# One maximum over two PSUM banks at a time, and a new order of SyncE's transfers in the eighth pair

## The chip, the cores and the metric

The kernel runs on one core of a Trainium2 chip. The metric is the device time of one execution in microseconds; before the change it is 1773.67 us, the median of three runs (1772.9 to 1773.98).

## The reference

A transformer block in fp32, for 8 sequences of 256 rows and 128 channels, with a context of 1601 rows and 96 channels for each:

```
h = layernorm(x, g1, b1);  x = attention(h, h,    wq1, wk1, wv1, wo1, bo1) + x
h = layernorm(x, g2, b2);  x = attention(h, cond, wq2, wk2, wv2, wo2, bo2) + x
h = layernorm(x, g3, b3);  a, gate = split(h @ w_ff1 + b_ff1);  out = (a * gelu(gate)) @ w_ff2 + b_ff2 + x
attention: 16 heads of 64; softmax(q k^T / 8) v; then @ wo + bo
```

The change lies in the second attention (the stage CROSS): 16 heads x 256 queries against 1601 context rows, for each of the 8 sequences.

## The kernel before

Values are split into a high part in fp32r and a low part, the rest; a product of two such values is made of two or three matmuls. The program has a self-attention stage (up to about 350 us), the cross-attention stage (up to about 1730 us) and a feed-forward. Every engine has its own program and meets the others at semaphores only.

The cross stage goes over 8 sequences (batches) and in each over 8 pairs of heads (hp 0 to 7; g is the pair's number over all, 0 to 63). The body of a pair has 13 steps, one for each tile of 128 context rows (CT = 13). `plan` (L353) writes down for each step what is done beside the main work, and TensorE, ScalarE and VectorE walk through the same list.

The main work of step t:

- TensorE makes the scores of tile t + 3 (L1674, four matmuls of 256 columns), then what the plan has for the step, then the values of tile t (L1700, L1701, L1703, three matmuls of 512 columns; for the last tile L1690 and L1694). The score bank of a tile must have been read by the exponentials of the tile three before.
- ScalarE makes the exponentials of tile t + 2 twice, in fp32 and in fp32r (L922, L923).
- VectorE makes the low part of tile t + 1 (`p_lo`, L1225), and after it what the plan has.

The plan's further work, all for pairs to come: the queries of the pair two ahead (step 0: matmuls L1613 to L1615, ScalarE's copy `q_hi`, VectorE's `q_lo` L1190), the row maxima of the pair two ahead, the outputs (step 2), scaling (step 3), z transposes (step 4 of hp 5), the differences' products with the keys (`kap`, L1425, at steps 5 to 8, at 4 to 7 for hp 7 and the first pairs), the query rest (step 10, L1437) and context transposes (hp 3).

Row maxima: softmax needs a bound of the scores in each of 512 rows (2 heads x 256). For each of 4 groups of 128 rows TensorE multiplies with the context in 4 parts, so 16 products a pair of 402 or 400 columns (`MXW`, `MX0`). Each goes to one of two PSUM banks in turn (`mx_ps`), and VectorE reduces each by itself (L1206) to one value. Product n may start when `mx_read` says that product n - 2 was reduced (L1628). After the sixteenth a last small reduction (L1216) gives the negated maximum `negm`, which SyncE puts into a row that the scores are seeded with. The 16 products are spread over steps 1 to 12, one or two a step (`share`). The maxima of pairs 1 to 3 are made by a list of their own (`CATCH_UP`) in the bodies of pairs 0 and 1.

Seeds: before the scores of a pair's first three tiles, VectorE or ScalarE copies the spread maxima into their PSUM banks (`seed_scores`, L1031 on VectorE, at steps 9 and 11 for most pairs).

SyncE issues the transfers in one order (`mrows`, L577 on): `row`, `spread_row`, `spread_rest`, `kap_rows(0)`, the last tile's row of `p_lo` (L609, which L1694 waits for, semaphore `prow_in`), `kap_rows(1)`. In the eighth pair of a batch (`new`) the next batch's differences come in as well, `d_rows` 0 to 3, each two transfers; 0 goes after `spread_row`, 1 and 2 before the last tile's row, 3 after it.

Of the kernel before, what the change touches and what calls it, by code (L numbers as in the profile page):

```python
# [34 lines left out]
F32 = mybir.dt.float32  # L35
F32R = mybir.dt.float32r
ACT = mybir.ActivationFunctionType
ALU = mybir.AluOpType
AX = mybir.AxisListType

P = 128
# [32 lines left out]
def count(value):  # L74

    return max(value, 0) if isinstance(value, int) else value
# [40 lines left out]
def build(nc, x, ctx, w, out):  # L117
# [4 lines left out]
    SKP = CT * P  # L122
    QROWS = P - DC

    MXW = [402, 400, 400, 400]
    MX0 = [0, 402, 802, 1202]
    assert MX0[-1] + MXW[-1] == sh.SK + sh.SK % 2

    SELF = Stage("self", QT, [P] * QT, P, P, P, 4, 4, 2)
    CROSS = Stage("cross", CT, [P] * CT, sh.CLAST, DC + 1, DC, 2, 4, 16)  # L130
    STAGES = (SELF, CROSS)

    with ExitStack() as stack:
# [52 lines left out]
        mxp = sb("mxp", [P, 4, 4, 4])  # L186
# [21 lines left out]

        mb = [t.rearrange("p a q c -> p (a q c)").bitcast(F32) for t in (zn_hi, zn_lo)]
        FAN = 8  # L210
        PLAIN = 2
        SEED_LIGHT, SEED_HEAVY = ("dve", "act", "dve"), ("dve", "act", "act")
        HEAVY = (4, 5, 6)
# [8 lines left out]
        ct32 = wt.rearrange("p a c d -> p (a c d)")[0:DC, SKP:SKP + CT_A * P]  # L222
        ct32_end = sb("ct32_end", [DC, (CT - CT_A) * P])

        banks = [stack.enter_context(nc.psum_tensor(f"bank{i}", [P, 512], F32)) for i in range(8)]
        s_ps = banks[0:3]
        u_ps = banks[3]
        mx_ps = banks[4:6]
# [86 lines left out]
        def mx_count(st, pr):  # L315

            return pr.g * st.mx_groups
# [35 lines left out]
        def plan(st, pr, last):  # L353

            steps = [[] for _ in range(st.nt)]
            nxt = pr.next(st.ahead, last)
            prep = needs_prep(st, pr, last)
            first = isinstance(pr.b, int) and pr.b == 0  # L360
            if st is SELF:
                before = pr.next(st.ahead - 1, last)
                if before:

                    steps[0].append(("mx", (before, range(1, 2))))
                if nxt:
                    steps[0].append(("q", (nxt, q_bank[st])))
                if first and pr.hp == 0:
                    steps[0] += [("b", 0), ("b", 1)]
                    steps[1].append(("wt1", 5))  # L370
                if first and pr.hp == 1:
                    steps[0] += [("b", 2), ("b", 3)]
                steps[0].append(("scale", 2))
                if nxt:
                    steps[1].append(("mx", (nxt, range(0, 1))))
                if prep:
                    steps[1].append(("z", None))
                if (pr.b, pr.hp) in SELF_PREP:
                    steps[1].append(SELF_PREP[pr.b, pr.hp])
                if last:  # L380
                    if pr.hp == 3:
                        steps[1].append(("cq", (C0, prep_ps)))
                    if pr.hp == 5:
                        steps[1].append(("qr", (C0, o_ps)))
                    for t in range(st.nt):
                        if (pr.hp, t) in C0_SHARES:
                            steps[t].append(("cmx", (C0, C0_SHARES[pr.hp, t])))
                steps[1].append(("out", None))
                return steps, nxt
            n0, n1 = 1, CT  # L390
            catching = first and pr.hp < len(CATCH_UP)
            if catching:
                for k in range(CT):
                    steps[k] += caught_up(pr.hp, k)
            if nxt:
                steps[6 if catching and pr.hp == 0 else 0].append(("q", (nxt, q_bank[st])))
                if not catching:
                    for k in range(n0, n1):
                        steps[k].append(("mx", (nxt, share(k - n0, n1 - n0))))
            steps[2].append(("out", None))  # L400
            steps[3].append(("scale", 1))
            if first:
                for k in range(CT):
                    if (pr.hp, k) in CROSS_FIRST:
                        steps[k].append(CROSS_FIRST[pr.hp, k])
            after = pr.next(1, last)
            if after:
                for k in range(4):
                    steps[(1 if pr.g == 0 else 4 if pr.g < 3 or pr.hp == NP_ - 1 else 5) + k].append(("kap", (after, k)))
            if pr.g == 0:  # L410
                steps[5].append(("qr", (after, m_ps)))
            if nxt:
                steps[10].append(("qr", (nxt, m_ps)))
            if prep:
                steps[4].append(("z", None))
            if pr.hp == PREP and not last:
                for k in range(4):
                    steps[5 + 2 * k].append(("prep", k))
            if last and pr.hp == NP_ - 2:
                steps[10].append(("w1", 0))  # L420
                steps[12].append(("w1", 1))
            if last and pr.hp == NP_ - 1:
                steps[5].append(("ffz", 0))
                steps[8].append(("ffz", 1))
            return steps, nxt

        def share(k, n):

            return range(16 * k // n, 16 * (k + 1) // n)
# [95 lines left out]
        def mrows(sp, st):  # L525
# [42 lines left out]
            def d_rows(b, n, parts=(x_old, x_new)):  # L568

                sp.wait_ge(dhi_done, 4 * b + n + 1)  # L570
                if b > 0:
                    sp.wait_ge(s["scores_ready"], (b * NP_ - 1) * CT + DGROUPS[n][-1] + 1)
                src = dk_hi[0:DC, dcols(n)].bitcast(F32).rearrange("p (o c) -> p o c", o=1).to_broadcast([DC, 2, dwidth(n)])
                for dst in parts:
                    sp.dma_start(dst[0:DC, :, dcols(n)].bitcast(F32), src).then_inc(d_in[n], 16)

            def body(pr, last):  # L577
                if st is CROSS:
# [6 lines left out]
                        spread_row(after)  # L585
                    if new:
                        d_rows(pr.b + 1, 0)
                    if spread:
                        spread_rest(after)
                    if pr.hp == 0 and pr.b > 0:  # L590
# [3 lines left out]
                    if pr.hp == 0 and not last:  # L594
# [3 lines left out]
                        if pr.b == 0:  # L598
                            sp.wait_ge(d_ready, 4)
                        load_context(sp, pr.b + 1)  # L600
                    if new:
                        d_rows(pr.b + 1, 1)
                    if after and pr.g == 0:
                        row(after)
                    if new:
                        d_rows(pr.b + 1, 2)
                    k = st.slot(pr.hp, CT - 1)
                    sp.wait_ge(s["exp_done"], (pr.g + 1) * CT)
                    sp.dma_start(p_lo[sh.CLAST:sh.CLAST + LEFT, k, :].bitcast(F32),  # L609
                                 p_hi[TWICE:sh.CLAST, k, :].bitcast(F32)).then_inc(s["prow_in"], 16)  # L610
                    if new:
                        d_rows(pr.b + 1, 3)
                    if after:
                        kap_rows(after, 1)
# [403 lines left out]
        def _(dve):  # L1018
# [168 lines left out]
            def queries(st, pr, bank):  # L1187
# [2 lines left out]
                v.tensor_tensor(out=q_lo[0:st.qrows, k, :], in0=bank[0:st.qrows, :],  # L1190
                                in1=q_hi[0:st.qrows, k, :].bitcast(F32), op=ALU.subtract).then_inc(s["qlo_done"], 1)

            def maxima(st, pr, groups, mx=None):
                s, k = S[st.name], pr.hp % st.nq
                mx = mx or mx_banks[st]
                for n in groups:
                    dve.wait_ge(s["mx_ready"], mx_count(st, pr) + n + 1)
                    if n == 0:

# [708 lines left out]
```

## Time and profile before

| | |
|---|---|
| median of 3 runs | 1773.67 us |
| profiled execution | 1774.35 us, span 1772.4 us |
| TensorE matmul busy | 1742.3 us, 98% |
| VectorE busy | 1496.6 us, 84% |
| ScalarE busy | 1497.6 us, 84% |
| GpSimd busy | 435.4 us, 25% |
| mean granted TensorE clock | 0.997 |
| reductions L1206 | 1024, 558.2 us |
| low parts L1225 | 960, 687.4 us |

The busy time of an engine is the time in which one of its instructions runs by the profile. Matmuls overlap, and so do the ends and starts of VectorE's and ScalarE's instructions: the distance of two starts says what an instruction takes of its engine, its duration when its result is there. PEld is the loading of a matmul's weights, which runs beside the matmul ahead.

### The profile page before, as it was taken

Reading aid. Unit: us, or ns where it says so; the run is one execution under the profiler, and the core shown is the slowest. Engines: PE = TensorE matmul, PEld = TensorE weight load, DVE = VectorE, ACT = ScalarE, POOL = GpSimd, SP = SyncE. Lnnn points to the kernel's source line nnn. Section 1 sums busy time; section 2 is a strip of 40 time slices with the busy share of each in tenths; the row PEclk is TensorE's granted clock in tenths of the full one; section 3 lists DMA queues with packets and bytes.
Section 4 is the critical chain, followed back from the end, with each engine's and each line's share of the span. In section 5 each row is a group of like instructions: output and inputs, shape, how many; then the busy total and the mean of one; then the engine's idle time right before and its main releaser. Section 6 shows DMA issues by size and latency. Waiting matters only on the chain.

```text
span 1772.4 us, 32568 instructions
## 1 busy us (share of the span) xinstructions
PE 1742.3 (98%) x10560; PEld 1504.9 (85%) x10560; DVE 1496.6 (84%) x3007; ACT 1497.6 (84%) x3250; POOL 435.4 (25%) x487
## 2 busy tenths in 40 slices
PE   8999999999999999999999999999999999999999
PEld 7888888878888888888888888888888888888877
DVE  5777777778898989889989889998999899889974
ACT  3688888868898999889988988998999899988893
POOL 0343333321230224023202311241223022301101
PEclk9999999999999999999999999999999999999999
DMA  4100020032335223533443353235323532352320
GB/s 121 13 2 1 3 41 2 2 91 44 55 56 125 52 52 63 117 54 57 89 93 58 55 109 68 52 57 111 77 52 55 128 55 52 53 110 52 55 48 25
DMA packets 147175, 106.46 MB, mean 60 GB/s; under 512 B 102144, under 2 KB 115328, under 8 KB 147008
## 3 DMA queue, kind: packets, MB, share of 16 engines
q1 hardware_dynamic: 146592, 104.24, 30.6%
q8 instruction: 88, 1.44, 0.3%
q14 instruction: 79, 0.65, 0.1%
q10 hardware_dynamic: 416, 0.13, 0.0%
HBM read 11.08 MB, written 1.05 MB: 7 GB/s over the span
## 4 chain that ended last, share of the span: by engine, by line
PE 84%; DVE 7%; DMA 3%; ACT 2%; SPq 2%; issue 1%; ACTq 0%; DVEq 0%
PE bank L1674 19%; PE bank L1700 10%; PE bank L1703 10%; PE bank L1701 10%; PE bank L1636 9%; PE bank L1592 6%; DVE mxp L1206 3%; DVE p_lo L1225 2%; PE bank L1425 2%; PE bank L1615 2%; PE bank L1613 2%; PE bank L1614 2%; PE bank L1632 2%; PE bank L1653 2%; PE bank L1654 2%; PE bank L1655 2%
## 5 line engine op out<-in xcount | busy, mean ns | idle before, releaser
L1225 DVE TENSOR_TENSOR p_lo<-p,p_hi 128x512 fp32r<-128x512 f32 (+1 forms) x960 | 687.4, 717 | 20.4 <-ACT p_hi L923 19.7
L1206 DVE TENSOR_REDUCE mxp<-bank 128x1 f32<-128x400 f32 (+1 forms) x1024 | 558.2, 566 | 67.7 <-PE bank L1636 60.3
L922 ACT ACTIVATE p<-bank 128x512 f32<-128x512 f32 x960 | 587.4, 612 | 17.4 <-PE bank L1674 12.6
L923 ACT ACTIVATE p_hi<-bank 128x512 fp32r<-128x512 f32 x960 | 595.4, 620 | 0.0
L1636 PE MATMUL bank<-ct_hi,q_hi 96*128 96x400 f32 (+1 forms) x1024 | 325.7, 357 | 3.8 <-DVE mxp L1206 2.6
L781 POOL TENSOR_TENSOR o_sum<-o_sb,o_sum 128x256 f32<-128x256 f32 x112 | 89.3, 797 | 934.2 <-ACT o_sb L889 934.2
L1700 PE MATMUL bank<-p_hi,cn_hi 128*97 128x512 f32 x768 | 313.2, 408 | 0.4 <-ACT u_sb L832 0.4
L1703 PE MATMUL bank<-p_lo,cn_hi 128*97 128x512 f32 x768 | 303.4, 395 | 0.2 <-DVE p_lo L1225 0.2
L1701 PE MATMUL bank<-p_hi,cn_lo 128*97 128x512 f32 x768 | 302.5, 394 | 0.0
L1674 PE MATMUL bank<-q_hi,a_both 128*128 128x256 f32 x832 | 234.5, 282 | 3.3 <-DMA x_new<-wt 3.1
L1674 PE MATMUL bank<-q_lo,a_both 128*128 128x256 f32 x832 | 234.5, 282 | 0.0
L1674 PE MATMUL bank<-q_hi,x_new 128*128 128x256 f32 x832 | 234.4, 282 | 0.0
L1674 PE MATMUL bank<-q_lo,x_new 128*128 128x256 f32 x832 | 233.8, 281 | 0.0
L1674 PEld LDWEIGHTS bank<-q_hi,a_both 128*128 128x128 f32 x832 | 156.7, 188 | 67.6 <-issue 9.1
L1636 PEld LDWEIGHTS bank<-ct_hi,q_hi 96*128 96x128 f32 x1024 | 179.3, 189 | 15.3 <-DVE mxp L1206 10.5
L1674 PEld LDWEIGHTS bank<-q_hi,x_new 128*128 128x128 f32 x832 | 156.7, 188 | 34.0
L832 ACT ACTIVATE wt<-bank 128x512 fp32r<-128x512 f32 (+3 forms) x259 | 134.8, 520 | 57.4 <-PE bank L1425 46.0
L1703 PEld LDWEIGHTS bank<-p_lo,cn_hi 128*97 128x97 f32 x768 | 124.9, 163 | 54.0 <-DVE p_lo L1225 0.9
L889 ACT ACTIVATE o_sb<-bank,rden 128x128 f32<-128x128 f32 x512 | 145.8, 371 | 28.3 <-DVE rden L1147 25.2
L1190 DVE TENSOR_TENSOR q_lo<-bank,q_hi 128x512 fp32r<-128x512 f32 (+1 forms) x128 | 88.1, 688 | 84.7 <-ACT q_hi L832 84.6
L1674 PEld LDWEIGHTS bank<-q_lo,a_both 128*128 128x128 f32 x832 | 157.1, 189 | 0.0
L1674 PEld LDWEIGHTS bank<-q_lo,x_new 128*128 128x128 f32 x832 | 156.8, 188 | 0.0
(157 smaller groups left out, 2854.4 us busy)
## 6 DMA issues: line engine op xcount, KB each, us to landing
x_new<-wt SPq DMA_DIRECT2D x128, 112.0 KB, 2.3
a_both<-wt SPq DMA_DIRECT2D x128, 112.0 KB, 2.2
x_new<-wt SPq DMA_DIRECT2D x128, 96.0 KB, 2.1
a_both<-wt SPq DMA_DIRECT2D x128, 96.0 KB, 2.1
zn_hi<-zn_hi SPq DMA_DIRECT2D x31, 224.0 KB, 3.9
zn_lo<-zn_lo SPq DMA_DIRECT2D x31, 224.0 KB, 3.9
x_new<-raw SPq DMA_DIRECT2D x16, 384.0 KB, 4.9
a_both<-raw SPq DMA_DIRECT2D x16, 384.0 KB, 4.9
```

Source lines behind the costliest of these rows:

```text
L832: return nc.scalar.activation(dst, src, ACT.Copy)
L889: i = nc.scalar.activation(o_sb[:, hh, j, :], bank[:, j * (D + 2):j * (D + 2) + D], ACT.Copy, scale=rden[:, QT * hh + j:QT * hh + j + 1])
L922: nc.scalar.activation(p_32[0:kr, k, :], s_ps[bank][0:kr, :], ACT.Exp, scale=SCALE)
L923: nc.scalar.activation(p_hi[0:kr, k, :], s_ps[bank][0:kr, :], ACT.Exp, scale=SCALE).then_inc(s["exp_done"], 1)
L1206: v.tensor_reduce(mxp[:, k, n // 4, n % 4:n % 4 + 1], mx[n % len(mx)][:, 0:MXW[n % 4]], AX.X, ALU.max).then_inc(s["mx_read"], 1)
L1225: v.tensor_tensor(out=p_lo[0:kr, k, :], in0=p_32[0:kr, k, :], in1=p_hi[0:kr, k, :].bitcast(F32), op=ALU.subtract).then_inc(s["plo_done"], 1)
L1592: ins = mm(bank[:, j * (D + 2):(j + 1) * (D + 2)], u_sb[0:st.drows, hp % 2, c:c + P], bm[0:st.drows, h, :], start=True, stop=True)
L1636: ins = mm(mx[n % len(mx)][:, 0:xw], q_hi[0:DC, k, c:c + P], ct_hi[0:DC, kp, x0:x0 + xw], start=True, stop=True)
L1674: ins = mm(dst[:, h], x_stat[2 * hh + part][:, c], q[:, k, h], start=False, stop=(part, hh) == (1, 1), skip_group_check=t >= NSB or pr.g > ...
L1700: mm(dst, vh, p_hi[0:kr, k, :], start=t == 0, stop=False)
L1701: mm(dst, vl, p_hi[0:kr, k, :], start=False, stop=False)
L1703: mm(dst, vh, p_lo[0:kr, k, :], start=False, stop=t == st.nt - 1).then_inc(s["pv_done"], 1)
```

## The change

Maxima of pairs from the fourth on (g >= 3, `TWO_FROM`): one reduction reads both banks (a tensor `mx_two` over banks 4 and 5) and is done eight times a pair in place of sixteen; it adds 2 to `mx_read`. The plan puts two products into each of the steps 1, 2, 4, 5, 7, 8, 10 and 11. TensorE's wait (L1628) is unchanged. So that the two parts of a couple have the same width, the second part is 402 columns too, two of which overlap with the first. In SyncE's eighth pair `d_rows` 1 moves ahead to stand behind `d_rows` 0, and `d_rows` 2 back behind the last tile's row.

```diff
-    MXW = [402, 400, 400, 400]
-    MX0 = [0, 402, 802, 1202]
+    MXW = [402, 402, 400, 400]
+    MX0 = [0, 400, 802, 1202]
...
+        TWO_FROM = 3
...
+        mx_two = stack.enter_context(nc.psum_tensor("mx_two", [P, 2, 512], F32))
+        banks += [mx_two[:, 0, :], mx_two[:, 1, :]]
...
-                    for k in range(n0, n1):
-                        steps[k].append(("mx", (nxt, share(k - n0, n1 - n0))))
+                    for i in range(8):
+                        steps[1 + 12 * i // 8].append(("mx", (nxt, range(2 * i, 2 * i + 2))))
...
                     if new:
                         d_rows(pr.b + 1, 0)
+                        d_rows(pr.b + 1, 1)
                     if spread:
                         spread_rest(after)
...
-                    if new:
-                        d_rows(pr.b + 1, 1)
                     if after and pr.g == 0:
                         row(after)
-                    if new:
-                        d_rows(pr.b + 1, 2)
                     k = st.slot(pr.hp, CT - 1)
                     sp.wait_ge(s["exp_done"], (pr.g + 1) * CT)
                     sp.dma_start(p_lo[sh.CLAST:sh.CLAST + LEFT, k, :].bitcast(F32),
                                  p_hi[TWICE:sh.CLAST, k, :].bitcast(F32)).then_inc(s["prow_in"], 16)
                     if new:
+                        d_rows(pr.b + 1, 2)
                         d_rows(pr.b + 1, 3)
...
+            def two_maxima(s, pr, n, mx):
+                k, w, i = pr.hp % CROSS.nq, MXW[n % 4], n % 4 // 2
+                dve.wait_ge(s["mx_ready"], mx_count(CROSS, pr) + n + 2)
+                if n == 0:
+                    dve.wait_ge(s["mrow_in"][k], count(pr.g // CROSS.nq * 64))
+                v.tensor_reduce(mxp[:, k, n // 4, i:i + 1], mx_two[:, :, 0:w], AX.XY, ALU.max).then_inc(s["mx_read"], 2)
+                if n == CROSS.mx_groups - 2:
+                    dve.wait_ge(s["mx_read"], mx_count(CROSS, pr) + n + 2)
+                    v.tensor_reduce(negm[:, k, :], mxp[:, k, :, 0:2], AX.X, ALU.max,
+                                    negate=True).then_inc(s["negm_ready"], 1)
...
             def maxima(st, pr, groups, mx=None):
...
                 for n in groups:
+                    if st is CROSS and pr.g >= TWO_FROM:
+                        if n % 2 == 0:
+                            two_maxima(s, pr, n, mx)
+                        continue
```

## Rows read from the trace of the kernel before

**Rows 1.** The page's first part, busy us (share of the span) xinstructions.

```profile
PE 1742.3 (98%) x10560; PEld 1504.9 (85%) x10560; DVE 1496.6 (84%) x3007; ACT 1497.6 (84%) x3250; POOL 435.4 (25%) x487
```

**Rows 2.** Busy time by stretch: start:end, length, busy (x) PE, PEld, DVE, ACT, POOL, clock, DMA.

```profile
742.60:763.10 20.50, 20.50 (x127) 17.79 (x126) 18.83 (x42) 18.37 (x39) 1.08 (x1) 1.00 0.31 56
```

**Rows 3.** Waits, 398 to 1700 us: who <- for whom, us, times, longest.

```profile
PE bank L1694 <- DMA p_lo<-p_hi: 7.5, 5, 2.1
PE bank L1694 <- DVE p_lo L1225: 3.5, 2, 1.8
...
PEld bank L1636 <- DVE mxp L1206: 5.7, 19, 0.4
```

**Rows 4.** Groups by line: operation, shapes, count | busy us, mean ns | idle before.

```profile
L1206 DVE TENSOR_REDUCE mxp<-bank 128x1 f32<-128x400 f32 (+1 forms) x1024 | 558.2, 566 | 67.7 <-PE bank L1636 60.3
...
L1203 DVE TENSOR_REDUCE negm<-bank 128x2 fp32r<-128x512 f32 x128 | 87.4, 685 | 6.0 <-PE bank L1632 2.4
```

**Rows 5.** Timeline of PE, four stretches: start us, us, line, operation [idle before].

```profile
637.41 0.40 PE L1690 MATMUL bank<-p_hi,cn_hi 128*97 128x512 f32 x1
...
753.23 0.54 PE L1636 MATMUL bank<-ct_hi,q_hi 96*128 96x400 f32 x2
753.60 0.39 PE L1425 MATMUL bank<-w,wk_r 96*128 96x512 f32 x1
753.83 0.39 PE L1700 MATMUL bank<-p_hi,cn_hi 128*97 128x512 f32 x1
...
759.13 0.28 PE L1674 MATMUL bank<-q_hi,a_both 128*128 128x256 f32 x1
...
786.82 0.42 PE L1636 MATMUL bank<-ct_hi,q_hi 96*128 96x402 f32 x1
...
788.24 0.34 PE L1636 MATMUL bank<-ct_hi,q_hi 96*128 96x400 f32 x1
...
792.02 0.35 PE L1636 MATMUL bank<-ct_hi,q_hi 96*128 96x402 f32 x1
...
793.37 0.35 PE L1636 MATMUL bank<-ct_hi,q_hi 96*128 96x400 f32 x1
```

**Rows 6.** Timeline of DVE, stretches from 636 to 862 us.

```profile
636.51 0.56 DVE L1206 TENSOR_REDUCE mxp<-bank 128x1 f32<-128x400 f32 x1
...
753.62 1.05 DVE L1206 TENSOR_REDUCE mxp<-bank 128x1 f32<-128x400 f32 x2 [0.30 <-PE bank L1636]
754.59 0.68 DVE L1225 TENSOR_TENSOR p_lo<-p,p_hi 128x512 fp32r<-128x512 f32 x1
...
757.47 0.68 DVE L1031 COPY bank<-zn_hi 128x512 f32<-128x512 f32 x1
...
786.77 0.69 DVE L1190 TENSOR_TENSOR q_lo<-bank,q_hi 96x512 fp32r<-96x512 f32 x1 [0.88 <-ACT q_hi L832]
787.38 0.68 DVE L1225 TENSOR_TENSOR p_lo<-p,p_hi 128x512 fp32r<-128x512 f32 x1
787.98 0.56 DVE L1206 TENSOR_REDUCE mxp<-bank 128x1 f32<-128x402 f32 x1
...
861.84 1.30 DVE L1225 TENSOR_TENSOR p_lo<-p,p_hi 128x512 fp32r<-128x512 f32 x1
```

**Rows 7.** Timeline of ACT in the body of 784.5 us.

```profile
786.13 0.61 ACT L832 ACTIVATE q_hi<-bank 128x512 fp32r<-128x512 f32 x1
```

**Rows 8.** Timeline of PEld, a load of weights that waited for a reduction.

```profile
637.12 0.19 PEld L1636 LDWEIGHTS bank<-ct_hi,q_hi 96*128 96x128 f32 x1 [0.36 <-DVE mxp L1206]
```

**Rows 9.** Timeline of PE at the end of an eighth pair.

```profile
720.43 0.39 PE L1690 MATMUL bank<-p_hi,cn_hi 128*97 128x512 f32 x1
722.02 0.44 PE L1694 MATMUL bank<-p_lo,cn_end 67*97 67x512 f32 x1 [1.20 <-DMA p_lo<-p_hi]
```

**Rows 10.** Chain of waits in the same stretch: start us, us, what.

```profile
717.32 4.57 DMA p_lo<-p_hi
```

**Rows 11.** Timeline of SyncE's issues in the same stretch: start us, us of issuing.

```profile
713.20 0.66 SPq L575 DMA_DIRECT2D a_both<-raw  x1
...
715.40 1.61 SPq L575 DMA_DIRECT2D x_new<-raw  x1
717.32 1.44 SPq L609 DMA_DIRECT2D p_lo<-p_hi  x1
```

More of the change, by code:

```diff
@@ L223, in build @@
         ct32_end = sb("ct32_end", [DC, (CT - CT_A) * P])
-        banks = [stack.enter_context(nc.psum_tensor(f"bank{i}", [P, 512], F32)) for i in range(8)]
+        banks = [stack.enter_context(nc.psum_tensor(f"bank{i}", [P, 512], F32)) for i in range(4)]
+        mx_two = stack.enter_context(nc.psum_tensor("mx_two", [P, 2, 512], F32))
+        banks += [mx_two[:, 0, :], mx_two[:, 1, :]]
+        banks += [stack.enter_context(nc.psum_tensor(f"bank{i}", [P, 512], F32)) for i in (6, 7)]
         s_ps = banks[0:3]
```

## The prediction

> **What bounds the kernel now.** Read the engines' shares first: TensorE (PE) is busy 98% of the span, VectorE (DVE) and ScalarE (ACT) 84% [rows 1]. A share can hide waits, so next one stretch: the body (the 13 steps of one pair) at 742.6 us lasts 20.50 us, PE is busy for all of them, at full clock; DVE has 1.67 us left [rows 2]. So PE's own columns are the bound, and the total can fall only by PE's waits or rise by new ones. The waits from 398 us on are few: the matmul L1694 at the end of a body, 7.5 + 3.5 = 11.0 us in seven places, and the loads of the maxima products behind a reduction, 5.7 us in 19 [rows 3]. Nothing else that the change touches can be gained. What can be lost is room: each reduction of a maxima bank now runs beside PE because the next product has the other bank.
>
> I count in 60 bodies (pairs 2 to 61, by number g: each has the new plan and makes the products of the pair two ahead), and write "+x" for us after the start of a product.
>
> **Cost of the new reduction.** The trace has none over 804 values. A 400-column one takes 566 ns, one of 512 in two rows 685 ns [rows 4]: 1.06 ns a value, nothing to see for the second row, so 804 give 0.99 us; I take 0.985. Above it stands the case that nothing is merged, 2 x 566 = 1.13. Below it: two back to back give DVE free again after 754.59 - 753.62 = 0.97 [rows 6], the same work without the last instruction's tail of some 0.08; I take 0.91 for DVE free, and as the low end for the result too. So merging gives DVE about 0.06 us a couple, 0.5 us a body. DVE isn't the bound: worth nothing by itself.
>
> **Term A, the couple of step 2.** In the body of 784.5 us the first product starts at 786.82 [rows 5], held by ACT's copy of the queries (q_hi, 786.13 + 0.61) [rows 7]. DVE needs the same copy: q_lo at 786.77, low part at 787.38, and the first reduction only at 787.98 [rows 6], +1.16. Today that is harmless: the product of step 2 (788.24) has the other bank. In the change both products of step 1 are long there when DVE comes, the reduction runs +1.16 to +2.145, and the load of weights for step 2's first product can follow at about +0.05 more: where PE waited before, a reduction ended at 636.51 + 0.56 = 637.07 and the load began at 637.12 [rows 6, 8]. So +2.195. PE would be ready at 788.24 - 786.82 = 1.42, plus 0.185 for the second product of step 1 (half of 753.60 - 753.23) [rows 5]: +1.605. That is 0.59. A load that starts late isn't hidden either: after 637.12 the next matmul came at 637.41, 0.29 instead of 0.185 [rows 5, 8], 0.10 more. 0.68 a body, x 60 = **+41 us**. Behind the waiting product stand, in PE's order, the outputs, the values and the scores of all following tiles; DVE and ACT wait for those, so nothing makes it up. Ends: 0.91 and no late-load cost give 0.51 a body, 31 us; 1.13 gives 0.83, 50 us.
>
> A page speaks for the change here. The Trainium skill, "VectorE: DVE Perf Modes", section on the TRN2 errata, prices a read from PSUM at 120 cycles plus one per value and tells authors to use few large operations: by it (an estimate) 804 values take 0.96 us, one couple saves 0.125 us and a body 1.0 us of DVE. The trace agrees with the length and not with the saving, since consecutive operations overlap; by the page's length A would be 1.5 us smaller.
>
> **Term B, step 5 behind step 4.** Here DVE is on time: with two products in a step, it starts 0.39 after the first (753.62 against 753.23) [rows 5, 6], and must now wait for the second, +0.575. Result at +1.56, load at +1.61. PE is ready at 793.37 - 792.02 = 1.35 [rows 5] plus 0.185 = +1.535. 0.08 and the late load's 0.10: 0.18. Bodies 5 and 7 of a batch have other PE work (z transposes, a kap product) between and lose nothing; 45 others x 0.18 = **+8**. Ends 0 and 15 (0.33 x 45).
>
> **Term C, the rest.** Step 8 behind 7 has a kap product between (753.83 - 753.60 = 0.23 [rows 5]): +1.77 against +1.61, free. Steps 11 behind 10 have the query rest, half of that: +1.65 against +1.61, the load just late, 0.05 x 60 = 3. The seed of step 9 stands on DVE behind step 8's reduction: done at +0.575 + 0.91 + 0.68 + 0.05 = 2.2; PE needs it for the scores of step 10. Today that is 0.98 before time (757.47 + 0.68 against 759.13) [rows 5, 6], then only about 0.15. Where low parts take 1.30 instead of 0.68 (861.84, beside GpSimd's work) [rows 6], in two bodies a batch, it comes about 0.3 late: 15 x 0.3 = 4.5. Together **+7.5**, ends 0 and 20.
>
> **Term D, pair 3.** Its products are made one at a time in the body of pair 1, by the old catch-up list. DVE blocks at an even product until the odd one of the next step is there, and twice a third follows at once: 0.39 + 0.985 + 0.05 - 0.185 + 0.10 = 1.35 each, and once step 2's 0.7. **+3.5**, ends 1 and 6.
>
> **Term E, SyncE's order.** In the eighth pair of seven batches L1694 needs a 4 KB row, issued at 717.32 behind four 384 KB transfers (first 713.20, last 715.40) [rows 11], and it takes 4.57 us to land [rows 10]; L1690 starts at 720.43 and L1694 at 722.02 instead of 0.23 later [rows 9], 1.36 lost. With that 0.16 a place above the shown idle, 11.0 + 7 x 0.16 = 12.1. In the new order two of the four go early, where they wait for the same scores as kap_rows that already stood there, and two go behind the row; it then lands in some 2 us, 719.4, a us before 720.67. What is moved past: the spread transfer and the first kap rows now queue behind 768 KB more, but the seeds need the spread at step 9 and the scores the kap rows at step 10; the third difference goes out about 3.4 us later and is needed at step 4 of the next pair, some 10 us on. **-12**, ends -12 and 0.
>
> **Term F.** The 19 waits of rows 3 sit mostly at steps 10 to 12, where the last reductions crowd; there is no maxima step 12 any more. **-5**, ends -6 and 0. The widened second product (2 columns) and the shorter last reduction (8 values less) are 0.
>
> Sum: 41 + 8 + 7.5 + 3.5 - 12 - 5 = +43. The profiled execution took 1774.35 us (span 1772.4 and 1.95 around it), so 1817.3; the median shown is 0.68 lower, 1773.67: **1816.6 us**.
>
> **Rivals.**
> 1. Faster, 1757: the merged reduction frees DVE so far ahead that the next couple never waits, and E and F remain: 1773.67 - 17. It decides at one point: the reduction of step 1 would have to start at +0.58 instead of +1.16. For it: DVE ends a body's maxima a step earlier. Against: its start is set by ACT's q_hi through two operations of 0.6 us, neither of which is touched.
> 2. The same in half, 1785: DVE gets there early enough that step 2 loses like step 5, 0.15 x 60 = 9 instead of 41. For it: the low part of step 1 could already lie behind. Against: it is behind q_lo in DVE's order.
> 3. Dearer, 1850: the read over two banks costs as two instructions, 1.13 us. 0.147 more in steps 2, 5 and 11, 24 us, the step 8 couple and the seeds miss their small room, 9 us. Against: the 512-value one in two rows shows nothing of it.
> 4. SyncE's new order doesn't do it (the row still late, or the spread or kap rows late instead): E is 0, 1829.
>
> **How the numbers follow.** My forecast 0.60, rivals 0.11, 0.10, 0.07 and 0.09, and 0.03 that all is hidden and the gains too. About 0.2% (3.5 us) is what a measurement can tell from no change. Faster: rival 1 and a little, 0.12. Same: 0.04. Slower: the rest, 0.84. The forecast's own range, from the ends of A to C taken half way, is 1796 to 1836. The range of 8 in 10 must take in rivals 2 and 4: 1784 to 1838.
>
> **What would show it.** A: waits of L1636 on mxp by VectorE's new line near 60 x 0.6, once a body, and bodies of about 21.4 us in place of 20.5. B: a second, small one at step 5. E: no wait of L1694 on its row at the end of the eighth pair. Cost: the new reduction's mean near 985 ns. The forecast is wrong if the product of step 2 starts within 1.7 us of that of step 1, and far off if the scores of step 10 wait for seeds in most bodies.

## The result: 1841.6 us, 4.1% slower than before

The changed kernel takes 1841.59 us (median of 4 runs, 1839.47 to 1847.12) against 1773.29 us (4 runs) before: ratio 1.0407, 95% interval 1.0388 to 1.0427. I had said slower, by 43 us, in a range of 1784 to 1838. The direction was right; the loss is 68 us, and the time lies 3.6 us above the range.

The profile's page of the changed kernel, first part and the two groups that the change made [rows 1, 4]:

```profile
span 1838.5 us, 32507 instructions
PE 1779.7 (97%) x10560; PEld 1510.5 (82%) x10560; DVE 1476.5 (80%) x2519; ACT 1500.6 (82%) x3250; POOL 399.9 (22%) x487
L1202 DVE TENSOR_REDUCE mxp<-mx_two 128x1 f32<-128x804 f32 x488 | 483.1, 990 | 148.0 <-PE mx_two L1656 141.1
L1656 PE MATMUL mx_two<-ct_hi,q_hi 96*128 96x402 f32 (+1 forms) x1024 | 302.3, 374 | 35.5 <-DVE mxp L1202 31.8
```

The merged reduction takes 990 ns (I took 985). VectorE is busy for 20 us less in all than before, and its reductions wait 141 us for TensorE: the change does what it says, for an engine that was not the bound. TensorE has the same 10560 matmuls, and the span is 66 us longer.

Waits of the changed kernel, 398 to 1790 us (who <- for whom: us, times, longest), answering to [rows 3]:

```profile
...
PEld mx_two L1656 <- DVE mxp L1202: 57.1, 124, 1.4
PEld bank L1694 <- issue: 33.4, 61, 2.2
PE mx_two L1656 <- DVE mxp L1202: 31.8, 70, 1.2
...
PE bank L1694 <- DMA x_new<-wt: 7.8, 10, 1.7
...
PE bank L1694 <- DVE bank L1033: 2.8, 9, 0.4
```

Before, the loads of maxima products waited 5.7 us in 19 places; now 57.1 in 124, with the matmul's own waits besides. The waits of the last tile's matmul (11.0 us before, L1694 there, L1714 here) are gone. The scores, which carry the number L1694 in this kernel, wait for transfers and for seeds instead. The 61 waits of their weight loads that have no releaser ("issue") all stand at step 10.

To set each term of the forecast against a number I took TensorE's timeline apart. Between the starts of two matmuls lies 0.118, 0.184 or 0.234 us when nothing is late (256, 400 and 512 columns); what is more than that is a loss, booked to its step. Over bodies 2 to 61 this gives, in us, with "last" for the last tile's matmul:

| step | 2 | 5 | 6 | 8 | 10, first pair | 10, other pairs | 11 | 12 | last | bodies 2 to 61 |
|---|---|---|---|---|---|---|---|---|---|---|
| before | 5.0 | 0.6 | 0.2 | 0 | 0.1 | 6.2 | 0.6 | 5.3 | 12.2 | 1269.4 |
| changed | 48.4 | 12.6 | 0 | 3.2 | 8.2 | 12.1 | 9.9 | 0.4 | 0 | 1336.3 |

The rest (steps 0, 1, 3, 4, 7, 9) goes from 11.2 to 10.6. The columns are good to about 1 us. About 5 us of step 2 are no loss: they stand behind the outputs, 0.08 a body, in both rows. A body is named by its pair: step 10 of the first pairs is that of hp 0.

### The profile page after: what moved, and what is told of

Read it like the earlier page. It is cut to its first block, busy times and chain, and to the rows that moved or that the text cites. A ratio compares the mean times of both kernels' runs of the same rounds, so it can differ in the third digit from the quotient of the medians.

```text
span 1838.5 us, 32507 instructions
## 1 busy us (share of the span) xinstructions
PE 1779.7 (97%) x10560; PEld 1510.5 (82%) x10560; DVE 1476.5 (80%) x2519; ACT 1500.6 (82%) x3250; POOL 399.9 (22%) x487
## 3 DMA queue, kind: packets, MB, share of 16 engines
HBM read 11.08 MB, written 1.05 MB: 7 GB/s over the span
## 4 chain that ended last, share of the span: by engine, by line
PE 71%; DVE 10%; ACT 9%; SPq 4%; issue 3%; DMA 3%; DVEq 0%; ACTq 0%
PE bank L1694 15%; PE mx_two L1656 10%; PE bank L1720 8%; PE bank L1723 8%; PE bank L1721 8%; PE bank L1612 6%; DVE mxp L1202 4%; ACT p L924 3%; DVE p_lo L1245 2%; DVE q_lo L1192 2%; PE bank L1445 2%; ACT p_hi L925 2%; ACT q_hi L834 2%; PE mx_two L1652 2%; PE bank L1673 2%
## 5 line engine op out<-in xcount | busy, mean ns | idle before, releaser
L1245 DVE TENSOR_TENSOR p_lo<-p,p_hi 128x512 fp32r<-128x512 f32 (+1 forms) x960 | 674.6, 719 | 14.8 <-ACT p_hi L925 13.7
L1202 DVE TENSOR_REDUCE mxp<-mx_two 128x1 f32<-128x804 f32 x488 | 483.1, 990 | 148.0 <-PE mx_two L1656 141.1
L1656 PE MATMUL mx_two<-ct_hi,q_hi 96*128 96x402 f32 (+1 forms) x1024 | 302.3, 374 | 35.5 <-DVE mxp L1202 31.8
L1694 PE MATMUL bank<-q_hi,a_both 128*128 128x256 f32 x832 | 237.8, 286 | 12.4 <-DMA x_new<-wt 7.8
L1694 PE MATMUL bank<-q_hi,x_new 128*128 128x256 f32 x832 | 234.4, 282 | 0.0
L1694 PE MATMUL bank<-q_lo,a_both 128*128 128x256 f32 x832 | 233.9, 281 | 0.0
L1694 PE MATMUL bank<-q_lo,x_new 128*128 128x256 f32 x832 | 232.8, 280 | 0.0
L1694 PEld LDWEIGHTS bank<-q_hi,a_both 128*128 128x128 f32 x832 | 156.4, 188 | 87.7 <-issue 33.4
L1656 PEld LDWEIGHTS mx_two<-ct_hi,q_hi 96*128 96x128 f32 x1024 | 156.1, 189 | 72.0 <-DVE mxp L1202 57.1
L834 ACT ACTIVATE wt<-bank 128x512 fp32r<-128x512 f32 (+1 forms) x255 | 132.8, 521 | 90.0 <-PE bank L1445 76.2
L1694 PEld LDWEIGHTS bank<-q_hi,x_new 128*128 128x128 f32 x832 | 156.6, 188 | 34.0
L1694 PEld LDWEIGHTS bank<-q_lo,a_both 128*128 128x128 f32 x832 | 156.9, 189 | 0.0
L1694 PEld LDWEIGHTS bank<-q_lo,x_new 128*128 128x128 f32 x832 | 156.5, 188 | 0.0
L1612 PEld LDWEIGHTS bank<-bm,u_sb 128*128 128x128 f32 (+1 forms) x1024 | 132.1, 190 | 5.6 <-issue 1.5
```

Of the source, the lines that this page charges most:

```text
L834: return nc.scalar.activation(dst, src, ACT.Copy)
L1202: v.tensor_reduce(mxp[:, k, n // 4, i:i + 1], mx_two[:, :, 0:w], AX.XY, ALU.max).then_inc(s["mx_read"], 2)
L1245: v.tensor_tensor(out=p_lo[0:kr, k, :], in0=p_32[0:kr, k, :], in1=p_hi[0:kr, k, :].bitcast(F32), op=ALU.subtract).then_inc(s["plo_done"], 1)
L1612: ins = mm(bank[:, j * (D + 2):(j + 1) * (D + 2)], u_sb[0:st.drows, hp % 2, c:c + P], bm[0:st.drows, h, :], start=True, stop=True)
L1656: ins = mm(mx[n % len(mx)][:, 0:xw], q_hi[0:DC, k, c:c + P], ct_hi[0:DC, kp, x0:x0 + xw], start=True, stop=True)
L1694: ins = mm(dst[:, h], x_stat[2 * hh + part][:, c], q[:, k, h], start=False, stop=(part, hh) == (1, 1), skip_group_check=t >= NSB or pr.g > ...
```

## The experiments

Each kernel ran beside the kernel before on the same chip (medians of before 1769.7 to 1772.6 us); ratios are to that. Twelve ran.

### The two halves of the change

**sp_only**: the kernel before with SyncE's new order alone. **mx_only**: the changed kernel with SyncE's old order.

```
 d_rows(pr.b + 1, 0)
+d_rows(pr.b + 1, 1)
 spread_rest(after)
...
-d_rows(pr.b + 1, 1)
 row(after)
-d_rows(pr.b + 1, 2)
 sp.dma_start(p_lo ...)
+d_rows(pr.b + 1, 2)
 d_rows(pr.b + 1, 3)
```

> The kernel before with SyncE's new order alone. Theory (the order gives and takes): the last matmul of the eighth pair loses its 12 us of waits, but the next body's row of maxima is issued behind two more differences, so that in the first pair of seven batches the first kap rows land late and the scores of step 10 wait, by 0.5 to 1 us each, 3 to 7 us: 1764 to 1768. Rival (as predicted, the order only gives): 1761, no wait at step 10 of the first pairs. Rival (the late kap rows belong to the maxima's new places): also 1761.

Measured: 1773.01 us, 1.0019 [1.0007, 1.0031].

> The changed kernel with SyncE's old order. If the two edits add up and the order gives 12 and takes 8 here: 1845 (4 more than the changed kernel), with 12 us of waits at the last matmul of the eighth pairs back and no wait over 0.2 us at step 10 of the first pairs. If the order only gives: 1854.

Measured: 1846.76 us, 1.0432 [1.0416, 1.0449].

The maxima cost it all; SyncE's order, from which I expected 12 us, brings nothing by itself. Beside the new maxima it seems to bring 5 us, but the two intervals (1.0388 to 1.0427 with it, 1.0416 to 1.0449 without) overlap: mx_only loses 11.4 us at the last matmul again, and at step 10 of the first pairs 1.9 in place of 8.2. The trace of sp_only says why the order alone is worth nothing. The 12.2 us at the last matmul are gone, but step 10 of the first pairs now loses 9.4 us (0.1 before) and of the eighth pairs 7.3 (0.5 before). Which transfer is late shows where the first pair's scores of step 10 start. SyncE in the kernel before, then ScalarE in it (start us, us of issuing or running, line):

```profile
900.85 0.77 SPq L523 DMA_DIRECT2D cn_hi<-cn_lo  x1
902.97 1.19 SPq L551 DMA_DIRECT2D a_both<-wt  x2
902.35 0.60 ACT L832 ACTIVATE wt<-bank 128x512 fp32r<-128x512 f32 x1 [0.31 <-PE bank L1425]
```

and SyncE and TensorE in the changed kernel:

```profile
926.77 0.77 SPq L527 DMA_DIRECT2D cn_hi<-cn_lo  x1
927.65 1.18 SPq L555 DMA_DIRECT2D a_both<-wt  x2
928.87 1.22 SPq L555 DMA_DIRECT2D x_new<-wt  x2
932.02 0.36 PE L1694 MATMUL bank<-q_hi,a_both 128*128 128x256 f32 x1 [1.46 <-ACT p_hi L925]
```

Before, kap_rows(0) goes out 0.02 us after ScalarE's copy ends (902.35 + 0.60 = 902.95), with SyncE idle since 901.62. Changed, it goes out 0.11 us after load_end (926.77 + 0.77), and the copy had been done at 925.90. The two transfer pairs of kap_rows(0) take SyncE until 930.09, and the scores start 1.93 us later, with TensorE idle for 1.46. In the kernel before the same distance is 905.42 to 907.45, 2.03 us, with nothing lost. In all seven first pairs of that kernel it is 2.01 to 2.04, and where the changed kernel is late, 1.91 to 2.01: some 0.1 us of slack in front of these scores, no more. I had written "needed at step 10", and taken that for room.

### Where a couple stands

**mx_apart**: the changed kernel with other places for the couples, so that none stands in the step behind the first or the seventh. Four stand close, in steps 5 to 8, beside kap products in most pairs. **two_old_plan**: merged reductions, the products at their old places (one or two a step). SyncE's order is the new one in the first, the old one in the second.

```
-steps[1 + 12 * i // 8].append(("mx", (nxt, range(2 * i, 2 * i + 2))))
+steps[(1, 3, 5, 6, 7, 8, 10, 12)[i]].append(("mx", (nxt, range(2 * i, 2 * i + 2))))   # mx_apart
+for k in range(n0, n1): steps[k].append(("mx", (nxt, share(k - n0, n1 - n0))))        # two_old_plan
```

> The changed kernel with the eight couples in steps 1, 3, 5, 6, 7, 8, 10, 12 in place of 1, 2, 4, 5, 7, 8, 10, 11: no couple follows the next step's unless a kap product lies between. Theory (TensorE waits because one couple fills both banks and the next comes a step later): the waits of steps 2, 5 and 11 go, 43 + 12 + 9 = 64 us: 1778, up to 10 more where low parts are slow beside GpSimd's work. Rival (the merged reduction itself, or two products in a step, costs the time wherever they stand): above 1820.

Measured: 1799.87 us, 1.0172 [1.0157, 1.0187].

> The merged reduction alone: SyncE's order and the places of the products as before (16 over steps 1 to 12, one or two a step). Theory (a couple's first product waits until the last couple's reduction, begun 0.45 after its second product or later, is done): step 2 holds a couple's second product and waits for nothing; steps 4, 10 and 12 wait about 0.24 each, steps 6, 7 and 9 under 0.1: 0.9 a body, 50 us, less than 5 of them at step 2: 1815 to 1825. Rival (the new places are the cause): 1775 to 1780. Rival (the merged read is dear wherever it stands): like the changed kernel, 1842.

Measured: 1945.27 us, 1.0979 [1.096, 1.0998].

In mx_apart steps 2, 5 and 11 lose 5.8, 0.8 and 0.6 us: what terms A, B and half of C were made of is gone, so their cause is the couple in the step before. The time is 22 us over my number, because the couples that still stand close lose again (step 6 8.7, step 7 2.8, step 8 4.2 us), step 12, which has a couple again, loses 6.2 (5.3 in the kernel before, 0.4 in the changed one), and step 10 loses 28.5.

two_old_plan was the largest miss: I had expected a little less than the changed kernel, and it is 104 us slower than that. Three lines of VectorE's timeline, then two of TensorE's, show it (start us, us, operation [idle before <- releaser]):

```profile
851.29 1.00 DVE L1204 TENSOR_REDUCE mxp<-mx_two 128x1 f32<-128x804 f32 x1 [1.03 <-PE mx_two L1658]
852.20 0.68 DVE L1035 COPY bank<-zn_hi 128x512 f32<-128x512 f32 x1
852.80 0.68 DVE L1247 TENSOR_TENSOR p_lo<-p,p_hi 65x512 fp32r<-65x512 f32 x1
```

```profile
850.84 0.35 PE L1658 MATMUL mx_two<-ct_hi,q_hi 96*128 96x402 f32 x1
853.03 0.36 PE L1696 MATMUL bank<-q_hi,a_both 128*128 128x256 f32 x1 [0.93 <-ACT p_hi L927]
```

Where a couple is split over two steps, VectorE comes to the merged reduction in the first of them and stands in front of it until TensorE has made the odd product in the next: 1.03 us here, 250.8 us in 197 places over the stage. The seed and a low part stand behind it in VectorE's order, and TensorE then waits for the seed: its scores come at 853.03, after the copy that ended at 852.88. The row names an exponential as the releaser, but the scores of step 12 in every body in which they are late start 0.145 to 0.148 us after the seed's copy ends, and 0.06 to 1.1 us after an exponential, so it is the seed. So the plan of the changed kernel, both products of a couple in one step, is not the cause of its loss but what makes merging bearable at all. My term D (pair 3, made by the catch-up list one product a step) is this in small: body 1 goes from 23.32 to 26.04 us, 2.7, where I had 3.5.

### The reduction's place and length

**one_by_one**: the changed kernel's places, but every bank reduced by itself (`TWO_FROM = 99`). **short_max**: merged, but over 402 of the 804 values, so the maxima are of half of the context rows. **reduce_first**: in step 1 the reduction stands ahead of the low part.

```
-v.tensor_reduce(mxp[...], mx_two[:, :, 0:w], AX.XY, ALU.max)
+v.tensor_reduce(mxp[...], mx_two[:, :, 0:w // 2], AX.XY, ALU.max)   # short_max
...
+turned = st is CROSS and t == 1 and pr.g >= 2 and nxt                # reduce_first
-if ahead:
+if ahead and not turned:                                            # reduce_first
     low_part(*ahead)
...
     maxima(st, *arg)
+    if turned:
+        low_part(*ahead)
```

> The changed kernel, its places and its order, but each product reduced by itself again, so that a product waits for the one two before it. Theory (the wait is for the whole couple's reduction): step 2's first product waits only for the first reduction, +1.16 + 0.57 + 0.05 = 1.78 against 1.6, its second for the second, together about 0.47 a body (28 us) in place of 0.72 (43), and steps 5 and 11 wait for nothing (21 us), the seeds for 5 us less: 1800. Rival (the places alone make the loss): 1838 and more. Rival (the couple alone makes it): 1775.

Measured: 1818.40 us, 1.0273 [1.0251, 1.0296].

> The changed kernel with a reduction that reads only the first half of each bank, 402 values in place of 804 (the maxima are taken over half of the context; products and waits are the same). Theory (the wait is the length of the reduction behind its late start): 0.42 us less at step 2, which then waits 0.3 a body (18 us, from 45), steps 5, 8 and 11 wait for nothing (25 us less): 1841.6 - 52 = 1790, with the first pairs' waits at step 10 left. The start of the reduction behind the couple's second product tells what its 0.45 against 0.385 is: 0.45 if it is the pattern of two rows, 0.385 if it is the length. Rival (TensorE waits for another thing at step 2): no change there.

Measured: 1793.16 us, 1.0126 [1.0099, 1.0152].

> The changed kernel with one edit: in step 1 VectorE does the reduction ahead of the low part of tile 2. Theory (the low part is half of what holds the first reduction until +1.16): it starts at about +0.6, is done at +1.6, and step 2 waits 0.2 a body in place of 0.75: 1841.6 - 32 = 1810. Rival (the low part then comes late for TensorE's values, or ScalarE's copy of the queries holds the step anyway): 1830 or more, with waits of step 2's values on p_lo.

Measured: 1816.44 us, 1.0257 [1.0237, 1.0277].

With single reductions at the same places step 2 still loses 42.1 us, steps 5 and 11 only 0.8 and 3.2. So step 2's loss is the new place of the products much more than the merged read: VectorE gets to both of them only behind `q_lo` and the low part, and two reductions in a row take it about as long as a merged one (1.05 us from the start of the first to the end of the second). Its step 10 loses 26.8 us, 14.3 of them in the first pairs. What merging itself costs is steps 5, 8 and 11, some 6 us of step 2, and the seeds in part. short_max says the same from the other side: at half the length step 2 falls to 23.3 us, 5 to 0.6, 11 to 3.0.

reduce_first changes one thing in the chain of step 1. In the changed kernel, VectorE's and then TensorE's timeline of a body:

```profile
759.50 0.69 DVE L1192 TENSOR_TENSOR q_lo<-bank,q_hi 96x512 fp32r<-96x512 f32 x1 [0.97 <-ACT q_hi L834]
760.11 0.68 DVE L1245 TENSOR_TENSOR p_lo<-p,p_hi 128x512 fp32r<-128x512 f32 x1
760.71 0.98 DVE L1202 TENSOR_REDUCE mxp<-mx_two 128x1 f32<-128x804 f32 x1
759.53 0.62 PE L1656 MATMUL mx_two<-ct_hi,q_hi 96*128 96x402 f32 x2
761.03 0.28 PE L1694 MATMUL bank<-q_lo,x_new 128*128 128x256 f32 x1
761.74 0.63 PE L1656 MATMUL mx_two<-ct_hi,q_hi 96*128 96x400 f32 x2 [0.43 <-DVE mxp L1202]
```

The reduction starts 1.18 us after the first product (my +1.16) and ends at 761.69; the next product starts at 761.74, 0.59 behind the 761.15 at which it was due. In reduce_first the same body:

```profile
731.59 0.69 DVE L1192 TENSOR_TENSOR q_lo<-bank,q_hi 96x512 fp32r<-96x512 f32 x1 [0.96 <-ACT q_hi L834]
732.34 0.99 DVE L1202 TENSOR_REDUCE mxp<-mx_two 128x1 f32<-128x804 f32 x1
731.63 0.61 PE L1659 MATMUL mx_two<-ct_hi,q_hi 96*128 96x402 f32 x2
733.39 0.64 PE L1659 MATMUL mx_two<-ct_hi,q_hi 96*128 96x400 f32 x2
```

It starts 0.71 after the first product, and the next product comes 1.76 after it in place of 2.21. Step 2 loses 20.7 us in place of 48.4. The chain that I had written down for term A (ScalarE's copy, `q_lo`, low part, reduction, load) is the one that sets it. Step 2 then loses some 0.27 us a body beside the 0.08 that is no loss, but the first pairs' step 10 loses 12.4 us in place of 8.2, so the time falls by 25.

### SyncE's order, mended

**sp_mended**: the kernel before with another order. Difference 1 stays ahead of the last tile's row; 2 goes behind it, and 3 into the next body. **kap_first** adds: load_end behind kap_rows(0). **ctx_later** adds: the next context's load behind kap_rows(1). **after_kap**: the changed kernel with load_end behind kap_rows(0). **apart_ctx**: mx_apart with ctx_later's order.

```
 spread_row(after)
 if new: d_rows(pr.b + 1, 0)
+if pr.hp == 0 and pr.b > 0: d_rows(pr.b, 3)          # sp_mended
 spread_rest(after)
-load_end(sp, pr.b, pr.bs % 2)                        # kap_first
 kap_rows(after, 0)
+load_end(sp, pr.b, pr.bs % 2)                        # kap_first
-load_context(sp, pr.b + 1)                           # ctx_later
 if new: d_rows(pr.b + 1, 1)
-if new: d_rows(pr.b + 1, 2)                          # sp_mended
 sp.dma_start(p_lo ...)
-if new: d_rows(pr.b + 1, 3)                          # sp_mended
+if new: d_rows(pr.b + 1, 2)                          # sp_mended
 kap_rows(after, 1)
+load_context(sp, pr.b + 1)                           # ctx_later
```

> The kernel before with another order of SyncE: difference 1 stays where it was, 2 goes behind the last tile's row, and 3 into the first pair's body, between spread_row and spread_rest, where SyncE sits idle for 2 us. Theory (difference 1 ahead of the spread makes the scores of step 10 wait in the eighth pairs, 7 us, and the two differences ahead of the next row of maxima make them wait in the first pairs, 9 us, and these two took back the 12 us of the last matmul): both are gone and the 12 us stay: 0.993 of before, 1760 to 1763. Rival (any order of the same transfers only moves the wait, since the queue is full there): 1.000.

Measured: 1765.71 us, 0.9969 [0.9957, 0.998].

> The kernel before, with SyncE's order changed only: in the eighth pair difference 0 goes behind spread_row, 1 ahead of the last tile's row and 2 behind it; 3 goes in the first pair's body between spread_row and spread_rest; and, new against sp_mended, load_end in that body moves behind kap_rows(0). My theory: sp_mended still loses 10.6 us at step 10 of the seven first pairs because kap_rows(0) is issued 0.10 us behind load_end's end, where in the kernel before it is issued 0.02 us behind ScalarE's last kap copy, and the scores of step 10 start 1.9 to 2.0 us after its fourth transfer's issue ends. Behind the copy instead it goes 0.4 to 1.1 us earlier, and TensorE loses 4 us or less there: 1759 us, ratio 0.993 (0.991 to 0.995). Rival 1: the loss at step 10 is not kap_rows but the seeds or SyncE's later row: no change against sp_mended, 0.997. Rival 2: load_end now lands too late for the last tile's values (step 12 of the first pair): a wait of 1 us or more there in seven bodies, 0.997 to 1.002.

Measured: 1763.96 us, 0.9966 [0.9954, 0.9978].

> The changed kernel, with load_end in the first pair's body moved behind kap_rows(0) and nothing else. It asks whether the 8 us that the new order of SyncE gives back at step 10 of the first pairs are load_end's. My theory: kap_rows(0) goes out behind ScalarE's second kap copy (0.4 to 1.8 us earlier), the loss at step 10 of hp 0 falls from 8.2 to under 3 us, and the time from 1841 to 1835 (ratio to before 1.036 to 1.038). Rival: in this kernel the seeds of step 10 stand behind longer reductions and are late anyway, so it stays at 1841 (1.040).

Measured: 1839.34 us, 1.0394 [1.038, 1.0409].

> kap_first, with the load of the next context (first pair's body, 624 KB) moved from ahead of the last tile's 4 KB row to behind kap_rows(1). kap_first won 9 us at step 10 of the first pairs and lost 7.5 us in seven places at their last matmul. Two theories for that new wait: (a) the 4 KB row now goes out directly behind the 576 KB of the context and lands late, as behind the four 384 KB transfers in the eighth pair of the kernel before; (b) load_end itself, issued 2 to 4 us later, lands late. By (a) the wait at the last matmul is gone here: 7 us less than kap_first, 1756 to 1759 us, ratio 0.9925 (0.991 to 0.995). By (b) the wait stays and the time is kap_first's, 0.9966.

Measured: 1757.72 us, 0.9922 [0.9903, 0.994].

> mx_apart (merged reductions, couples in steps 1, 3, 5, 6, 7, 8, 10 and 12) with SyncE's whole order from ctx_later. In mx_apart 9.2 us of the loss at step 10 fell on the first pairs and 9.7 us on the eighth, places at which SyncE's new order alone lost 9.4 and 7.3 us too. My theory: those losses are SyncE's and add to those of the merged reduction; they go, and the time falls by 14 to 18 us from 1799.9: 1784 us, ratio 1.008 (1.006 to 1.011); what is left above ctx_later (steps 6, 7, 8, 12, some 20 us, and the catch-up) is what merging costs when no couple stands in the next step. Rival: the losses at step 10 are seeds behind longer reductions and stay: 1.017.

Measured: 1786.78 us, 1.0085 [1.0064, 1.0105].

sp_mended takes the eighth pairs' loss at step 10 away (7.3 us to 0) but not the first pairs' (10.6). kap_first takes that away too (1.4), and its time doesn't move: seven places at the last matmul now lose 7.5 us together. My theory held for step 10, and its second rival had the place and the size of the new wait, but not its cause: ctx_later shows that it isn't load_end. SyncE and TensorE in kap_first:

```profile
898.52 0.78 SPq L523 DMA_DIRECT2D cn_hi<-cn_lo  x1
899.41 0.42 SPq L513 DMA_DIRECT2D craw<-in_ctx  x1
899.87 0.72 SPq L514 DMA_DIRECT2D craw<-in_ctx  x1
900.64 0.30 SPq L515 DMA_DIRECT2D craw<-in_ctx  x1
900.99 0.62 SPq L609 DMA_DIRECT2D p_lo<-p_hi  x1
902.54 0.40 PE L1690 MATMUL bank<-p_hi,cn_hi 128*97 128x512 f32 x1
904.20 0.44 PE L1694 MATMUL bank<-p_lo,cn_end 67*97 67x512 f32 x1 [1.27 <-DMA p_lo<-p_hi]
```

The 4 KB row now goes out directly behind the context's transfers (one of them 576 KB), and what waits for it starts 2.6 us after its issue ended, instead of at 902.77. That is the picture of [rows 10, 11] with another large transfer in front. ctx_later separates it from load_end's own lateness: with the context behind, and load_end where kap_first has it, the wait is gone:

```profile
896.87 0.77 SPq L523 DMA_DIRECT2D cn_hi<-cn_lo  x1
898.22 0.63 SPq L602 DMA_DIRECT2D p_lo<-p_hi  x1
898.95 1.17 SPq L551 DMA_DIRECT2D a_both<-wt  x2
900.16 1.22 SPq L551 DMA_DIRECT2D x_new<-wt  x2
901.48 0.54 SPq L513 DMA_DIRECT2D craw<-in_ctx  x1
```

ctx_later takes 1757.72 us, 0.8% less than the kernel before, and is the best of the kernels here; its bodies 2 to 61 last 1257.5 us (1269.4 before). A rule of the Trainium skill ("DMA: Bandwidth & Descriptors", section on queues, rings and completion order) has each DMA engine consume its descriptors in ring order; by that rule a small transfer queues behind the large ones issued ahead of it, and the trace agrees in both places.

after_kap answers the same question in the changed kernel: the loss at step 10 of the first pairs falls from 8.2 to 2.5 us, and 4.9 come back at the last matmul. The time does not fall clear of the noise (1.0394 against 1.0407, overlapping intervals), where I expected 6 us. apart_ctx came out as expected: step 10 falls from 28.5 to 13.8 us, so half of mx_apart's loss there was SyncE's. Above ctx_later it still stands 29 us: 3.3 in body 1, the pair that makes pair 3's products, 25 in the others, most of them at steps 6, 7, 8 and 10. That is the smallest price of merging that these runs found.

## Why the prediction was right and where it fell short

In us, forecast and measured (from the table above):

| term | forecast | measured | |
|---|---|---|---|
| A, step 2 | +41 | +43.4 | 0.77 a body in most, less the 0.08 of before |
| B, step 5 | +8 | +12.0 | 0.26 a body, not 0.18 |
| C, step 8 | 0 | +3.2 | 0.28 in the seventh pairs, 0.1 in the eighth |
| C, step 11 | +3 | +9.3 | 0.10 a body, and 0.5 to 0.65 in six |
| C, seeds and step 10, other pairs | +4.5 | +5.9 | 3 of it in the sixth pairs |
| D, body 1 | +3.5 | +2.7 | |
| E, last matmul | -12 | -12.2 | |
| E, step 10 of the first pairs | 0 | +8.1 | |
| F, step 12 | -5 | -4.9 | |

The terms add up to 67.5 where I had 43; the median grew by 68.3, the span by 66.1. Of the 25 us between, C took 11 more, E gave back 8.1, B took 4 more and A 2.4. C missed by the most, in its size; E is where the mechanism was wrong.

**The step with the wrong mechanism is in term E**, in the sentence on what is moved past. The removal of the wait at the last matmul came out at -12.2, but the two differences that now go behind the last tile's row make SyncE's next turn later. The `row` of the first pair's body at 912.89 went out 3.56 us after the body's start (916.45) instead of 0.95 (891.76 after 890.81), and everything behind it with it: spread, load_end, kap_rows(0). I looked up when the receivers need these transfers by step and didn't look at whether they came early. The rows were there: an issue of kap_rows(0) that ends at 905.42 and scores at 907.45, at the 1.9 to 2.0 us of the late ones, is a chain with hardly any slack, though the waits list shows nothing of it. Rival 4 said that spread or kap rows might be late instead and named the right transfer; I gave it 0.09 and it holds two thirds of its price.

**C was mis-sized** in its steps 8, 10 and 11 (18.4 us in place of 7.5). I had nothing down for other work of VectorE that stands ahead of a couple's reduction. In six fourth pairs it copies transposed context in step 10 (L1038), and step 11 loses 0.5 to 0.65:

```profile
642.20 0.53 PE L1656 MATMUL mx_two<-ct_hi,q_hi 96*128 96x402 f32 x2
642.19 0.55 DVE L1038 COPY wt<-bank 96x384 f32<-96x384 f32 x1
643.26 0.98 DVE L1202 TENSOR_REDUCE mxp<-mx_two 128x1 f32<-128x804 f32 x1
```

The reduction starts at +1.06 and not +0.64. In the seventh pairs a low part of 1.8 us, beside GpSimd's work, holds the reduction of step 7 until +0.92, and step 8 loses 0.28. The sign that I had named for a forecast far off, scores of step 10 that wait for seeds in most bodies, is there too, at a small price. VectorE's seed, the load and the first scores of step 10 in the changed kernel:

```profile
773.72 0.68 DVE L1033 COPY bank<-zn_hi 128x512 f32<-128x512 f32 x1
774.52 0.19 PEld L1694 LDWEIGHTS bank<-q_hi,a_both 128*128 128x128 f32 x1 [0.28 <-issue]
774.55 0.36 PE L1694 MATMUL bank<-q_hi,a_both 128*128 128x256 f32 x1
774.75 0.28 PE L1694 MATMUL bank<-q_hi,x_new 128*128 128x256 f32 x1
```

The copy ends at 774.40 and the scores start 0.15 us behind it; so it is in 37 of the 60 bodies, and in none before. The next score comes 0.08 us late in 55 bodies (6 before), which makes 4.3 us. I had given this seed 0.15 us to spare. Last, I gave the couples of steps 8 and 11 room of 0.16 and 0.04 us, from four durations summed, and left out the late load's 0.10 at step 11. There an error of 0.06 decides, and it was there.

**B was mis-sized by the start of the reduction**, and the couples of C with it. Where VectorE stands ready, a single reduction starts 0.38 to 0.39 us after its product's start, in the kernel before and in this one. A merged one starts 0.64 after its couple's first product, that is 0.45 after the second (median of 118 in the changed kernel; 62 in mx_apart give the same). I had +0.575.

**A was mis-sized by other work**: its reduction starts behind a low part, so this 0.06 doesn't enter. But seven third pairs lose 0.33 us more, because an addition of 0.41 us (`xs`, L1157) stands between `q_lo` and the low part in them. [rows 5 to 7] show one body, and I took it for all.

**A's mechanism, size and ground held**: the chain behind `q_hi`, the late load, nothing that makes it up. So did D, F, the reduction's 0.985 us and the count of bodies. Rival 1 (faster) hung on the reduction starting at +0.58; it starts at +1.18. Even reduce_first, which gives it +0.71, still loses 21 us in step 2, so rival 2 is too low as well. Rival 3 is out by the 990 ns.

The rule of the Trainium skill that spoke for the change ("VectorE: DVE Perf Modes", TRN2 errata: a fixed part for each instruction, so few large ones) gave 0.96 us for 804 values, an estimate; the row has 0.99. The saving is only partly there: consecutive instructions of VectorE overlap, and its busy time fell by 20 us for 488 merged reductions, 0.04 each, a third of that page's fixed part of 0.125 us. Nothing of it reached the end, since VectorE had 1.67 us a body to spare already [rows 2].

**The range failed** where A to C's ends were cut short, to 1836, and then 1838. (Half way of what is written down would even be 1804 to 1831, not 1796 to 1836.) Three terms that all rest on one body's start times can miss in the same direction; their ends should have been added in full (50, 15 and 20 in place of 41, 8 and 7.5 give 1845), and E's give-back had a price of its own.

## What to carry to other kernels

Two PSUM banks filled in turn and emptied one by one are a pipeline. One instruction that reads both saves the reader little and makes the writer wait for the reader's whole queue: before such a merge, write down for each couple when the reader gets to it, not what it takes. Before moving a transfer, look at what is issued behind it, and measure the distance from issue to the instruction that needs it: where it is near the 2 us that a late one took here, there is no slack, though no wait is listed. A small transfer that something waits for goes ahead of the large ones, not behind them; in this kernel SyncE's order alone was worth 0.8%.

## What the runs showed of the hardware

- A reduction over 804 values in two PSUM banks takes 990 ns, two of 400 take 565 each; back to back the two take 1.05 from start to end (one_by_one).
- A reduction with the two-row pattern starts 0.45 us after the start of the product that it waited for, one over a single bank 0.385. It is the pattern and not the length: over 402 values (short_max) it is 0.45 again.
- The load of weights after a late reduction begins 0.05 us after its end, and the couple behind it takes 0.10 us more than one that was not held up.
- A transfer of 4 KB behind 576 or 1536 KB came 0.5 to 2.1 us after TensorE needed it (kap_first, and the kernel before); with nothing large directly ahead (ctx_later) TensorE never waited for it. What waits for the kap rows (112 and 96 KB) at step 10 of the changed kernel's first pairs starts 1.91 to 2.01 us after the end of their issue.
- Scores that wait for a seed start 0.145 to 0.148 us after the end of VectorE's copy (two_old_plan, 38 places at step 12).
